# A transformer layer on eight cores: three of five one-by-one row sums of softmax are added by VectorE first

## The chip, the cores and the metric

The kernel runs on all eight NeuronCores of one Trainium2 chip. Every core runs the same program on its own quarter of one batch row; no data passes between cores. The metric is device time in microseconds of the slowest core.

## The reference, cut to what matters

A pre-norm decoder layer on x of shape (2, 2048, 512): self-attention with 16 heads of 32 and rotary positions, then a small gelu layer against 77 context rows, then a linear layer with sign weights, each with a residual. What matters here is the softmax of self-attention:

```python
scores = jnp.einsum('bhqd,bhkd->bhqk', Q, K) / jnp.sqrt(jnp.float32(DK))
attn = jax.nn.softmax(scores, axis=-1)
out = jnp.einsum('bhqk,bhkd->bhqd', attn, V)
```

The kernel divides late: it sums exp(score − maximum) over the 2048 keys (the *row sums*), sums exp times V in the same way, and divides the second by the first at the end.

## The kernel before, in words

**Units, steps, tiles.** A core owns 512 queries and all 2048 keys. A first part (`project`, up to about 172 us) makes Q, K and V. The second part (`attend`) works in 8 *units*: 2 halves of 256 queries times 4 chunks of 4 heads. A unit runs over 16 *key tiles* of 128 keys, one per *step*; `NSTEP` is 128. I call the steps of a unit 0 to 15, and those of the next unit 16, 17, 18. A tile's scores lie transposed: 128 keys on the partitions, 4 heads x 256 queries = 1024 columns.

**One step on TensorE** (the stream in `@block.tensor` of `attend`): `scores(s, 0)` (two heads, line 978), then the uses of `STEP_USES[s]`, which in most steps is one block pair of scores for the *next* unit, from which VectorE takes the maxima (`Maxima.blocks`, line 280), then `scores(s, 1)`, then `values(s - 2)`: the products of exp with V of the tile of two steps ago (line 1000) and, for some tiles, its row sums (`row_sums`, line 987: a product with a matrix of ones into the upper half of bank `OV`). I call the block pair of line 280 in step k **M(k)**; it marks the step in the profile.

**ScalarE** evaluates exp in two halves per step from three score banks (`SC_BANKS`) into a ring of `NP` = 6 tiles (`pr`, line 1084). Exp of tile k overwrites tile k − 6, so it first waits until whoever sums tile k − 6 has read it: `ps_p` for tiles that GpSimd adds, `ps_d` for tiles that VectorE adds. TensorE may start the scores of half-step h only when the exp of half-step h − 3 has freed its bank.

**Who makes the row sums.** Tiles in `pool_tiles(u)` (11 of 16 in units 0 to 6) are added by GpSimd into `psum_p` (line 1212), 128x1024 elements at a time, and summed over keys by TensorE once per unit (the use `sum`, in step 5 of the next unit). Tiles in `dve_tiles(u)` are added by VectorE into `psum_d` (line 1124). All other tiles are summed by TensorE one by one. Before the change, `dve_tiles` is empty in units 0 to 6, and TensorE sums tiles 2, 5, 8, 11 and 14; in unit 7 VectorE adds six tiles.

**VectorE**, per step in this order: the uses of the step (maxima, `Maxima.reduce`, line 296, 128x1024 from PSUM, which frees one of the two ring slots that M needs), then `add_tile(s - 2)` where tile s − 2 is in `dve_tiles(u)[1:]`, then the work on the previous unit: `invert` in steps 10 and 12 (line 1133, reciprocals) and `multiply` in step 12 (line 1138, `aT`) for units 1 to 5, in steps 8 and 9 for units 6 and 7. `add_tile` adds the first two tiles of the tuple in one instruction, so a tuple of three tiles makes two instructions.

**GpSimd**, per step: the add of the step's tile if it has one, and `low` (line 1197) for the previous unit in step 14.

The waits that the change touches, in `values` (TensorE) and before exp (ScalarE):

```python
if k == KT - 1 and dve_tiles(u):
    pe.wait_ge(ps_d, adds_before(dve_tiles, u + 1))
    ins = row_sums(heads(psum_d[:, :]), OV, QH, False)

if s >= NP and (s - NP) % KT in dve_tiles((s - NP) // KT):
    act.wait_ge(ps_d, adds_done(dve_tiles, s - NP))
```

Bank `OV` is evacuated by ScalarE (line 1062) after the last product of a unit. Keys of later units come by DMA from the SP queue (line 255) at a unit's start.

Of the kernel before, what the change touches and what calls it, by code (L numbers as in the profile page):

```python
# [51 lines left out]
NU = HALVES * CH  # L52
# [13 lines left out]

def dve_tiles(u):

    return () if u < NU - 1 else (2, 4, 6, 8, 10, 12)


def invert_at(u):
# [841 lines left out]
def attend(nc, sb, sem, ps, ident, v_all, mxs, stacks, ring, late, out):  # L914


    with ExitStack() as st:
# [24 lines left out]
        with nc.Block() as block:  # L942
# [21 lines left out]
            def _(pe):  # L964
# [26 lines left out]
                def values(s):  # L991
                    u, k = s // KT, s % KT
                    c = unit(u)[1]
                    p = [pr[:, s % NP, h // 2, (h % 2) * QH:(h % 2 + 1) * QH] for h in range(HC)]
                    if k == 0:
                        after(pe, od_ok, u)
                    pe.wait_ge(ex, 2 * s + 2)
                    for h in range(HC):
                        d0 = (c * HC + h) * DK
                        ins = pe.matmul(ps[h * DK:(h + 1) * DK, OV, 0:QH], v_all[:, k, d0:d0 + DK], p[h],  # L1000
                                        start=(k == 0), stop=(k == KT - 1), skip_group_check=True, tile_position=(0, h * DK))
                    if k not in pool_tiles(u) + dve_tiles(u):
                        ins = row_sums(p, OV, QH, False)
# [3 lines that stand above are left out]
                    if s == NSTEP - 1:  # L1007
                        pe.wait_ge(ps_p, adds_before(pool_tiles, NU))
                        ins = row_sums(heads(psum_p[:, u % 2, :]), OV, QH, False)
                    ins.then_inc(pv, 1)  # L1010
# [273 lines left out]
```

## Time and profile before

| | |
|---|---|
| time, median of 3 runs | 453.11 us (452.6 to 454.37) |
| span of the profiled execution, slowest core | 454.3 us; the slowest of the three runs took 454.37 |
| spans of the eight cores | 448.3 to 454.3 us |
| busy: TensorE, VectorE, ScalarE, GpSimd | 403.2, 323.4, 217.8, 285.0 us |
| length of a unit (M(0) to M(0), unit 4) | 293.06 to 321.32: 28.26 us |

Busy shares are means over stages with different limits: the projection, seven regular units, and an eighth unit with the rest of the layer. Matmuls are pipelined, so busy time of TensorE is best read as the distance from one M to the next.

### The profile page before, as it was taken

How to read it: one execution, taken by the hardware profiler on the slowest of the kernel's cores; microseconds unless marked ns; L12 is line 12 of the kernel's file. 1: busy time of each engine (PE TensorE's matmuls, PEld its weight loads, DVE VectorE, ACT ScalarE, POOL GpSimd, SP SyncE). 2: the span in 40 equal slices, each digit the busy share in tenths (PEclk: the TensorE clock that was granted, in tenths of full speed). 3: DMA queues.
4: the chain of work that ended last, by engine and by line, in shares of the span. 5: the costliest groups of instructions: out<-in, count | busy, mean ns of one | idle time of the engine just before them, and what ended most of it. 6: DMA issues, size and time to landing. Idle time of an engine off the chain costs nothing.

```text
span 454.3 us, 7323 instructions; the slowest of 8 cores (448.3 to 454.3 us)
## 1 busy us (share of the span) xinstructions
PE 403.2 (89%) x2881; PEld 174.0 (38%) x2881; DVE 323.4 (71%) x359; ACT 217.8 (48%) x373; POOL 285.0 (63%) x152
## 2 busy tenths in 40 slices
PE   0879599969959997999999999999999989979874
PEld 0544244524423433334344443444444434333341
DVE  3998896486406986565697887978868972598566
ACT  1517142413210235666567676676744758844131
POOL 1093855187950085698797888979867878855110
PEclk9998778878876887888899999999999999989899
DMA  8942338932499707909129064190730000000001
GB/s 209 281 164 70 75 111 101 165 88 87 87 122 124 198 25 93 216 0 127 15 34 108 2 93 47 31 112 2 96 44 2 1 2 2 1 0 15 33 1 47
DMA packets 18858, 34.44 MB, mean 76 GB/s; under 512 B 2219, under 2 KB 10683, under 8 KB 18184
## 3 DMA queue, kind: packets, MB, share of 16 engines
q1 hardware_dynamic: 18824, 33.98, 41.3%
q8 instruction: 23, 0.38, 0.4%
q14 instruction: 11, 0.09, 0.1%
HBM read 27.64 MB, written 6.29 MB: 75 GB/s over the span
## 4 chain that ended last, share of the span: by engine, by line
PE 38%; DVE 12%; DMA 6%; issue 3%; POOL 2%; SPq 1%; ACT 1%; DVEq 0%
PE ps L1000 10%; PE ps L978 10%; PE ps L280 8%; DMA ks<-k_scr 6%; PE ps L987 4%; DVE rmax L296 3%; PE ps L783 2%; DVE aT L1138 2%; PE ps L819 1%; DVE rc L1133 1%; DVE psum_d L1124 1%; SPq L255 1%; DVE y L900 1%; POOL psum_p L1212 1%; PE ps L1029 1%
## 5 line engine op out<-in xcount | busy, mean ns | idle before, releaser
L296 DVE TENSOR_REDUCE rmax<-ps 128x2 f32<-128x1024 f32 x128 | 155.7, 1223 | 67.3 <-PE ps L280 65.6
L1212 POOL TENSOR_TENSOR psum_p<-psum_p,pr 128x1024 f32<-128x1024 f32 x69 | 163.7, 2372 | 41.4 <-ACT pr L1084 37.5
L1084 ACT ACTIVATE pr<-ps 128x512 f32<-128x512 f32 x256 | 148.6, 597 | 78.0 <-PE ps L978 74.2
L978 PE MATMUL ps<-qs,ks 97*128 97x256 f16 x512 | 100.3, 284 | 2.5 <-POOL ones L1191 2.5
L280 PE MATMUL ps<-ks,qs 96*128 96x512 f16 x256 | 83.4, 410 | 7.5 <-DMA ks<-k_scr 5.7
L1000 PE MATMUL ps<-pr,v_all 128*32 128x256 f32 x1024 | 84.3, 403 | 0.2 <-ACT od L1062 0.2
L978 PEld LDWEIGHTS ps<-qs,ks 97*128 97x128 f16 x512 | 40.0, 99 | 86.7 <-issue 39.7
L547 PE MATMUL ps<-xT,wkT 128*128 128x512 f16 x192 | 51.6, 435 | 5.3 <-DVE xT L464 5.3
L561 PE MATMUL ps<-wvT,xT 128*128 128x512 f16 x192 | 56.2, 444 | 0.0
L547 PEld LDWEIGHTS ps<-xT,wkT 128*128 128x128 f16 x192 | 20.8, 109 | 34.6 <-issue 28.0
L280 PEld LDWEIGHTS ps<-ks,qs 96*128 96x128 f16 x256 | 25.2, 103 | 22.5 <-issue 7.3
L561 PEld LDWEIGHTS ps<-wvT,xT 128*128 128x128 f16 x192 | 21.3, 111 | 30.3 <-issue 30.3
L1000 PEld LDWEIGHTS ps<-pr,v_all 128*32 128x32 f32 x1024 | 20.4, 109 | 28.6 <-issue 17.1
L605 ACT ACTIVATE v_all<-ps 128x512 f32<-128x512 f32 x16 | 9.5, 594 | 45.2 <-PE ps L561 45.2
L528 PE MATMUL ps<-ident,xin 128*128 128x128 f32 x64 | 13.3, 360 | 18.9 <-DVE xin L456 18.9
L651 POOL TENSOR_TENSOR rstd<-var,power 128x4 f32<-128x4 f32 x4 | 5.4, 1346 | 35.5 <-DVE var L450 35.5
L593 ACT ACTIVATE raw<-ps 128x512 f32<-128x512 f32 x20 | 11.7, 595 | 31.8 <-PE ps L547 31.7
L697 POOL TENSOR_SCALAR wfT<-prod 128x2048 f16<-128x2048 f32 x1 | 7.1, 7104 | 29.8 <-DMA prod<-in_wf 29.8
L1212 POOL TENSOR_TENSOR psum_p<-pr 128x1024 f32<-128x1024 f32 x8 | 18.9, 2358 | 10.9 <-ACT pr L1084 10.9
L665 POOL TENSOR_TENSOR prod<-raw,tab 128x512 f32<-128x512 f32 x10 | 15.0, 1502 | 16.8 <-DMA tab<-in_sin 9.2
L475 DVE TENSOR_TENSOR prod<-prod 128x512 f32<-128x512 f32 x10 | 13.7, 1370 | 14.7 <-POOL prod L668 14.5
L987 PE MATMUL ps<-pr,ones 128*32 128x256 f32 x296 | 23.5, 390 | 0.0
(87 smaller groups left out, 399.6 us busy)
## 6 DMA issues: line engine op xcount, KB each, us to landing
ks<-k_scr SPq DMA_DIRECT2D x48, 256.0 KB, 9.8
k_scr<-pair SPq DMA_DIRECT2D x32, 128.0 KB, 2.1
xin<-in_x SPq DMA_DIRECT2D x3, 1024.0 KB, 11.1
qs<-q_scr SPq DMA_DIRECT2D x12, 128.0 KB, 8.1
xin<-in_x SPq DMA_DIRECT2D x4, 256.0 KB, 4.3
v_all<-in_wk SPq DMA_DIRECT2D x1, 1024.0 KB, 8.8
tab<-in_cos SPq DMA_DIRECT2D x4, 256.0 KB, 10.3
tab<-in_sin SPq DMA_DIRECT2D x4, 256.0 KB, 10.4
```

The source lines that it names most:

```text
L280: ins = pe.matmul(self.ring.ps[:, self.ring.bank(use) + i, :], self.stacks.qs[0:SR, f, c * HC + h, use.qt * P:(use.qt + 1) * P], self.stac ...
L296: dve.tensor_reduce(self.rmax[:, use.u % 2, use.h:use.h + 2, use.qt, use.kb], self.ring.slot(use), AX_X, ALU.max).then_inc(self.ring.freed, 1)
L475: dve.tensor_tensor(prod[:, p, RE, :], prod[:, p, RE, :], prod[:, p, OS, :], ALU.subtract).then_inc(re_ok, 1)
L528: ins = pe.transpose(ps[:, T_BANKS[c], t * P:(t + 1) * P], xin[:, n % 2, t, c * P:(c + 1) * P], ident[:, :])
L547: ins = pe.matmul(ps[:, into, :], wT[m][:, r, c, col:col + P], xT[:, k, n, c, :], start=(c == 0 and i == 0), stop=(c == CH - 1 and i == 2))
L561: ins = pe.matmul(ps[:, into, :], xT[:, r, n, c, t * P:(t + 1) * P], wT[2][:, k, c, :], start=(c == 0 and j == 0), stop=(c == CH - 1 and j ...
L665: pool.tensor_tensor(prod[:, p, ES, :], even, sin, ALU.mult).then_inc(es_ok, 1)
L978: ins = pe.matmul(ps[:, sc_bank(s, half), i * QH:(i + 1) * QH], ks[u % 3][:, h, k * P:(k + 1) * P], qs[:, f, c * HC + h, :], start=True, s ...
L987: ins = pe.matmul(ps[h * DK:(h + 1) * DK, bank, col:col + QH], ones[:, :], p[h], start=start, stop=start, skip_group_check=True, tile_posi ...
L1000: ins = pe.matmul(ps[h * DK:(h + 1) * DK, OV, 0:QH], v_all[:, k, d0:d0 + DK], p[h], start=(k == 0), stop=(k == KT - 1), skip_group_check=T ...
L1084: act.activation(pr[:, s % NP, half, :], ps[:, sc_bank(s, half), :], ACT.Exp, scale=SM_SCALE).then_inc(ex, 1)
L1212: pool.tensor_tensor(acc, first, pr[:, s % NP, :, :].rearrange("p a n -> p (a n)"), ALU.add).then_inc(ps_p, 1)
```

## The change

In units 0 to 6, tiles 8, 11 and 14 are taken from TensorE's one-by-one row sums and given to VectorE; after tile 15 TensorE sums what VectorE made in one group of products. Nothing else is edited; all that follows comes from code that already serves unit 7.

```diff
 def dve_tiles(u):
 
-    return () if u < NU - 1 else (2, 4, 6, 8, 10, 12)
+    return (8, 11, 14) if u < NU - 1 else (2, 4, 6, 8, 10, 12)
```

The function that now runs in every unit on VectorE:

```python
def add_tile(s):
    u, k = s // KT, s % KT
    i = dve_tiles(u).index(k)
    dve.wait_ge(ex, 2 * s + 2)
    if i == 1:
        after(dve, pv, KT * u)
        first = pr[:, (s - k + dve_tiles(u)[0]) % NP, :, :].rearrange("p a n -> p (a n)")
    else:
        dve.wait_ge(ps_d, adds_before(dve_tiles, u) + i - 1)
        first = psum_d[:, :]
    dve.tensor_tensor(psum_d[:, :], first, pr[:, s % NP, :, :].rearrange("p a n -> p (a n)"), ALU.add).then_inc(ps_d, 1)
```

## Rows read from the trace of the kernel before

**Rows 1.** The page: TensorE's busy time, and the chain that ended last.
```profile
PE 403.2 (89%) x2881; PEld 174.0 (38%) x2881; DVE 323.4 (71%) x359; ACT 217.8 (48%) x373; POOL 285.0 (63%) x152
...
PE 38%; DVE 12%; DMA 6%; issue 3%; POOL 2%; SPq 1%; ACT 1%; DVEq 0%
```

**Rows 2.** One unit: length, busy of PE, PEld, DVE, ACT, POOL (instructions), granted clock, DMA.
```profile
297.00:325.00 28.00, 27.78 (x273) 11.70 (x272) 22.90 (x22) 19.31 (x35) 23.91 (x12) 1.00 0.45 58
```

**Rows 3.** VectorE by line, 225 to 330: busy, mean ns, idle before and its releaser.
```profile
L296 DVE TENSOR_REDUCE rmax<-ps 128x2 f32<-128x1024 f32 x60 | 72.6, 1222 | 19.0 <-PE ps L280 19.0
```

**Rows 4.** Timeline of TensorE, steps 12 to 18 of unit 4: start, us, line.
```profile
314.40 0.60 PE L280 MATMUL ps<-ks,qs 96*128 96x512 f16 x2
...
315.95 0.60 PE L280 MATMUL ps<-ks,qs 96*128 96x512 f16 x2
...
317.15 0.61 PE L987 MATMUL ps<-pr,ones 128*32 128x256 f32 x8
...
317.93 0.60 PE L280 MATMUL ps<-ks,qs 96*128 96x512 f16 x2
...
319.77 0.60 PE L280 MATMUL ps<-ks,qs 96*128 96x512 f16 x2
320.21 0.38 PE L978 MATMUL ps<-qs,ks 97*128 97x256 f16 x2
...
324.85 0.60 PE L280 MATMUL ps<-ks,qs 96*128 96x512 f16 x2
```

**Rows 5.** Timeline of VectorE, unit 4, steps 12 to 16.
```profile
317.15 1.42 DVE L1138 TENSOR_TENSOR aT<-od,rc 128x256 f32<-128x256 f32 x1
318.50 4.69 DVE L296 TENSOR_REDUCE rmax<-ps 128x2 f32<-128x1024 f32 x4
```

**Rows 6.** VectorE's reciprocal in step 12: first and last of five such units.
```profile
230.92 0.94 DVE L1133 RECIPROCAL rc<-od 128x128 f32<-128x128 f32 x1
...
349.63 0.94 DVE L1133 RECIPROCAL rc<-od 128x128 f32<-128x128 f32 x1
```

**Rows 7.** Timeline of GpSimd, unit 4: adds of tiles 12 and 13, then 15.
```profile
315.93 4.87 POOL L1212 TENSOR_TENSOR psum_p<-psum_p,pr 128x1024 f32<-128x1024 f32 x2 [0.48 <-ACT pr L1084]
...
321.39 2.35 POOL L1212 TENSOR_TENSOR psum_p<-psum_p,pr 128x1024 f32<-128x1024 f32 x1
```

**Rows 8.** Timeline of ScalarE, unit 4: exp of tiles 14 and 15.
```profile
318.93 2.30 ACT L1084 ACTIVATE pr<-ps 128x512 f32<-128x512 f32 x4
```

**Rows 9.** Unit 7, where VectorE adds tiles already: VectorE's adds and GpSimd's beside them.
```profile
399.40 3.38 DVE L1124 TENSOR_TENSOR psum_d<-psum_d,pr 128x1024 f32<-128x1024 f32 x1
...
411.40 1.22 DVE L1124 TENSOR_TENSOR psum_d<-psum_d,pr 128x1024 f32<-128x1024 f32 x1
...
396.84 4.86 POOL L1212 TENSOR_TENSOR psum_p<-psum_p,pr 128x1024 f32<-128x1024 f32 x2
...
411.62 3.23 POOL L1212 TENSOR_TENSOR psum_p<-psum_p,pr 128x1024 f32<-128x1024 f32 x1 [6.14 <-ACT pr L1084]
```

**Rows 10.** Idle of TensorE in units 6 and 7, and the granted clock (column 1.00) behind one.
```profile
369.82 0.27 PE L290 MATMUL ps<-ident,m 128*8 128x128 f32 x1 [1.63 <-DVE m L299]
...
404.33 2.87 PE L819 MATMUL ps<-wfT,xT 128*128 128x512 f16 x8 [1.86 <-DVE xT L881]
...
404.00:406.00 2.00, 1.67 (x6) 0.72 (x7) 1.97 (x4) 0.00 (x0) 1.48 (x1) 0.77 0.00 0
406.00:408.00 2.00, 2.00 (x11) 0.66 (x11) 1.92 (x3) 0.33 (x1) 0.00 (x0) 0.50 0.00 0
408.00:410.00 2.00, 2.00 (x16) 0.79 (x9) 0.01 (x1) 1.17 (x3) 0.00 (x0) 0.88 0.00 0
```

**Rows 11.** Unit 0 and its end: a stretch's busy and clock, GpSimd's adds, M(18).
```profile
204.00:225.00 21.00, 21.00 (x181) 8.26 (x181) 13.21 (x13) 12.71 (x22) 16.70 (x8) 0.81 0.59 76
...
201.92 7.33 POOL L1212 TENSOR_TENSOR psum_p<-psum_p,pr 128x1024 f32<-128x1024 f32 x3
...
209.01 0.70 PE L280 MATMUL ps<-ks,qs 96*128 96x512 f16 x2
```

## Prediction

> **What bounds the kernel now.** I read the page first: TensorE is busy 89% of the span and has the largest share of the chain that ended last [rows 1]. The change touches only the seven regular units, so I then took one unit as a stretch of its own [rows 2]: TensorE is busy 27.78 of 28 us at full clock, but GpSimd 23.91 and VectorE 22.90. TensorE sets the pace there, with two engines close behind. Next the timeline of TensorE: a step without a row sum takes 315.95 − 314.40 = 1.55 us, one with a row sum 317.93 − 315.95 = 1.98 [rows 4]. A row sum thus costs 0.43 us on the path. VectorE needs 1.17 us per maxima block when blocks stand in line (4.69 for four [rows 5]) and is otherwise idle between blocks waiting for TensorE [rows 3]; that idle time is 0.32 us in a 1.55 us step. The reader should also see one place in each unit where VectorE already falls behind: in step 12 it makes a reciprocal and `aT` after its maxima, block 13 starts only at 318.50 though M(13) ended at 316.55, four blocks then stand in line [rows 5], and M(15) comes 1.84 after M(14) instead of 1.55 [rows 4]. Five units (1 to 5) have this place [rows 6].
>
> **What the change removes.** Three row sums of tiles 8, 11, 14 go, one group over `psum_d` comes: two groups less, 0.86 us per unit, at most 7 x 0.86 = 6.0 us in all, if everything added lay beside other work.
>
> **What it adds: the price of an add.** Two adds of 128x1024 on VectorE per unit, at steps 13 (tile 11, with tile 8 as its first operand) and 16 (tile 14). The same instruction runs in unit 7: 1.22 us alone, 3.38 when GpSimd is adding [rows 9]. The trace shows the mechanism [rows 9]. GpSimd's two adds end at 396.84 + 4.86 = 401.70, VectorE's at 399.40 + 3.38 = 402.78, so it made nothing until GpSimd's add in progress was over and ended 1.08 us behind it. The other way round, GpSimd's 411.62 add took 3.23 instead of 2.35, while VectorE's ran to 412.62. So the two engines' adds exclude each other, instruction by instruction. `aT`, 0.43 us of work, takes 1.42 [rows 5] for the same reason: it ends at 318.57, 0.27 behind the first add of GpSimd's pair. The lower bound of an add is 1.22, the upper 3.38; which value holds follows from where GpSimd stands.
>
> The Trainium skill ("SBUF — State Buffer", section "SBUF: two separate sides") says that VectorE instructions with two SBUF inputs and GpSimd share a port pair as an exclusive lock, held for the whole instruction; this speaks against the change, and the trace agrees. Taken to the letter, a blocked add would end its full 1.22 us after the holder, not 1.08, which by ten adds would make 1.4 us more than the sum below; the measured 1.08 is used.
>
> **Walk through unit 4** (other units: same pattern). Tile 8's sum is gone from step 10, so all that [rows 4, 5, 7, 8] show from step 11 on is 0.43 earlier, and from M(14) on 0.86.
>
> 1. M(14) at 317.93 − 0.86 = 317.07. `aT` ends at 318.57 − 0.43 = 318.14, maxima block 13 at 319.24. M(15) waits for that ring slot as before: 319.77 − 0.43 = 319.34.
> 2. The first add is asked for at 319.24. GpSimd is in the second add of its pair, which ends at 320.80 − 0.43 = 320.37 [rows 7]. The add ends 1.08 later: 321.45.
> 3. Exp of tile 14 overwrites tile 8 in the ring of six, so ScalarE must wait for this add. Before, exp 14 ran from 318.93 [rows 8]. Now it starts at 321.47, and its first half ends at 322.07.
> 4. Three score banks: `scores(15, 1)` needs that half. It would come 0.44 after M(15) (320.21 − 319.77 [rows 4]), at 319.78; it comes at 322.10. **First stall: 2.32 us.** Queued behind it on TensorE are `values(13)` and all of step 16. M(16) is at 319.34 + 1.55 + 2.32 = 323.21, M(17) at 324.76. Maxima blocks 14 and 15 end at 322.6 and 323.8, in time for both.
> 5. The second half of exp 15 ends near 323.8 (four halves of 0.575 from 321.47 [rows 8]), so GpSimd's add of tile 15 runs from about 323.9 to 326.25. VectorE finishes block 16 at 325.05 (M(16) ends at 323.81, plus 1.23) and asks for the second add: it ends at 326.25 + 1.08 = 327.33.
> 6. `values(15)` is done on TensorE 0.75 + 0.43 after M(17), at 325.94, and waits for that add until 327.35. **Second stall: 1.4 us.** Queued behind it are step 18 and, through the evacuation of `OV`, `values(16)`.
> 7. M(18) is at 324.76 + 1.55 + 0.43 (the group) + 1.4 = 328.14, against 324.85 [rows 4]: **3.3 us later**, with the three savings inside. What follows runs at the old pitch, as VectorE and GpSimd have caught up by then; the keys' loads land relatively earlier.
>
> **The sum.** Units 1 to 5: 5 x 3.3 = 16.5. Unit 0 has no reciprocals, and its clock is 0.81 of 2.4 GHz up to 225 us [rows 11], so a row sum is 0.43/0.81 = 0.53 there and VectorE's slack larger; the first add hides. GpSimd adds three tiles back to back from 201.92 [rows 11], and the second add meets the middle one: M(18) shifts between −1.1 (just ahead of it) and +0.8 (behind it); I take +0.8 as GpSimd is never free there. Unit 6 has no maxima to take and VectorE is mostly idle in it: −0.9. Then the clock. In the unit before, an idle of 1.63 on TensorE left it at full speed; one of 1.86 was followed by the low level, 1.2 GHz, for about 3.4 us (0.23, 0.50 and 0.12 of three stretches of 2 us lost, 1.7 us in all) [rows 10]. The first stall idles TensorE 322.10 − 319.94 = 2.16 us, nearer to the second of these. A fall costs 0 to 1.7 us a unit; as 1.4 of it would be spent in the second stall anyway, I take 0.5, five times: 2.5. Sum: 16.5 + 0.8 − 0.9 + 2.5 = **+18.9 us**. The profiled execution, 454.4 with next to nothing around its span, would become 473.3; its time is 1.3 above the median of 453.1, so the median becomes **472.0**.
>
> **The rivals.** Half a per cent, 2.3 us, is about what a measurement of this kernel tells from no change.
>
> - *No exclusion* (chance 0.08): each add takes 1.22. Then the first add ends at 320.46, the first stall is 1.3, the second 0.4, M(18) comes at 326.1 and a unit loses 1.25: 6.2 − 1.1 − 0.9 = +4.3, **457.4**. Against it: [rows 9].
> - *Only one of the stalls* (0.12): the second add slips in ahead of GpSimd's tile 15, because exp 15 is later than I have it. M(18) is then 1.9 late: 9.5 − 1.1 − 0.9, with the clock at 0 to 2.5: +7.5 to +10, **461 to 463**.
> - *The slack holds it all* (0.05, the other side): the ring of six covers the first add, so exp 14 is not held, and the saving stays: 453.1 − 6.0 = **447.1**. It decides if the first add ends before about 318.5, when exp 14 would start. For it: VectorE has some 5 us idle per unit [rows 2]. Against it: that idle lies before step 10; by step 13 VectorE is 1.95 us behind, and the ask itself comes at 319.24.
> - *Worse* (0.15): the clock falls at each stall without cover, 1.7 more twice a unit, or each add waits out a full GpSimd add (3.38). Five units x (3.3 + 3.4) − 0.1 = +33 at the most, +24 halfway: **477 to 486**.
> - *Mixed* (0.05): the gain in units 0, 6 and the loss elsewhere cancel to within half a per cent.
>
> My forecast, 466 to 477, has 0.55. The range leaves out the faster and mixed cases, most of no exclusion, and the worst end: **458 to 482**. Faster 0.05, same 0.05, slower 0.90.
>
> **What would show it.** In the profile after: `psum_d` adds in units 1 to 5 of more than 2 us each, ending 1.1 behind an end of a GpSimd add; exp 14 in each of those units released by VectorE; TensorE idle about 2.2 us ahead of `scores(15, 1)` and 1.4 ahead of the group over `psum_d`; a unit near 31.5 us instead of 28.26; unit 6 shorter by 0.9. The prediction is wrong if exp 14 is not held, if adds take 1.22 beside GpSimd's, or if the clock after the stalls stays at half for longer than before [rows 10].

## The result, and the profile after

The changed kernel takes 473.85 us (median of 4 runs, 473.31 to 475.19) against 452.96 for the kernel before on the same chip: ratio 1.047, 95% interval 1.0445 to 1.0496. That is 20.9 us slower; 18.9 were forecast, 472.0 in all. Times and ratios here leave out executions in a second, slower state of the chip (one each of tiles_8_11, tiles_0_1 and units_0_and_6, and two of the kernel before).

The page of the slowest core, busy time and chain, to be set beside [rows 1]:

```profile
PE 401.2 (85%) x2769; PEld 170.8 (36%) x2769; DVE 343.9 (73%) x373; ACT 216.9 (46%) x373; POOL 292.7 (62%) x152
...
PE 39%; DVE 15%; issue 5%; ACT 2%; POOL 1%; ACTq 0%; DVEq 0%; POOLq 0%
PE ps L978 11%; PE ps L1000 11%; PE ps L280 9%; DVE rmax L296 5%; DVE psum_d L1124 4%; PE ps L987 3%; DVE rc L1133 2%; PE ps L783 2%; PE ps L819 1%; ACT pr L1084 1%; DVE y L900 1%; PE ps L1029 1%; DVE y L904 1%; DVE stat L866 1%; DVE xr L864 1%
```

TensorE has 112 matmul records fewer (56 of 128x256, each recorded twice) and only 2 us less busy time; VectorE has 14 instructions and 20 us more; `psum_d` now stands in the chain.

Steps 14 to 18 of unit 4 on the slowest core. First TensorE (start, us, line, idle before and its releaser), to be set beside [rows 4]:

```profile
326.39 0.60 PE L280 MATMUL ps<-ks,qs 96*128 96x512 f16 x2
...
328.75 0.60 PE L280 MATMUL ps<-ks,qs 96*128 96x512 f16 x2 [0.65 <-DVE rmax L296]
331.61 0.61 PE L978 MATMUL ps<-qs,ks 97*128 97x256 f16 x2 [2.26 <-ACT pr L1084]
...
333.57 1.06 PE L280 MATMUL ps<-ks,qs 96*128 96x512 f16 x2
...
336.40 1.03 PE L280 MATMUL ps<-ks,qs 96*128 96x512 f16 x2
...
338.04 0.61 PE L987 MATMUL ps<-psum_d,ones 128*32 128x256 f32 x8
...
338.82 0.60 PE L280 MATMUL ps<-ks,qs 96*128 96x512 f16 x2
```

Then VectorE's two adds, GpSimd's adds (the first line holds those of tiles 10, 12 and 13, the last that of tile 15), and ScalarE's exp 14 and 15, which answer to [rows 5], [rows 7] and [rows 8]:

```profile
328.61 2.23 DVE L1124 TENSOR_TENSOR psum_d<-pr 128x1024 f32<-128x1024 f32 x1
...
335.81 1.22 DVE L1124 TENSOR_TENSOR psum_d<-psum_d,pr 128x1024 f32<-128x1024 f32 x1
...
322.41 7.35 POOL L1212 TENSOR_TENSOR psum_p<-psum_p,pr 128x1024 f32<-128x1024 f32 x3
...
333.10 2.34 POOL L1212 TENSOR_TENSOR psum_p<-psum_p,pr 128x1024 f32<-128x1024 f32 x1 [1.73 <-ACT pr L1084]
...
330.96 2.07 ACT L1084 ACTIVATE pr<-ps 128x512 f32<-128x512 f32 x4 [2.95 <-DVE psum_d L1124]
```

Read them in order of time. GpSimd's add of tile 13 ends at 322.41 + 7.35 = 329.76. VectorE's first add, started at 328.61, ends at 330.84, 1.08 behind it. Exp 14 starts 0.12 later, having waited 2.95 us for `psum_d`, and `scores(15, 1)` (331.61) has waited 2.26 for exp 14. That is the forecast first stall. The second is not there: the second add is asked for at 335.81, when GpSimd's add of tile 15 has been over since 335.44, and takes 1.22. What stands in its place is the clock. The next rows are stretches of the same unit: busy us of PE, PEld, DVE, ACT and POOL, then the granted clock, to be set beside [rows 10]:

```profile
328.00:331.00 3.00, 0.70 (x3) 0.11 (x2) 3.00 (x3) 0.05 (x2) 3.00 (x2) 0.91 0.00 0
331.00:333.00 2.00, 1.39 (x10) 0.34 (x10) 2.00 (x2) 2.00 (x4) 0.37 (x1) 0.50 0.00 0
333.00:335.00 2.00, 2.00 (x13) 0.75 (x9) 0.44 (x2) 0.62 (x2) 1.90 (x1) 0.50 0.95 162
335.00:337.00 2.00, 2.00 (x13) 0.77 (x13) 2.00 (x2) 0.95 (x2) 0.44 (x1) 0.50 1.08 131
337.00:339.00 2.00, 2.00 (x23) 0.84 (x21) 1.25 (x2) 1.12 (x3) 0.64 (x1) 0.93 1.07 129
```

At 0.50 (1.2 GHz) M(16) to M(17) takes 2.83 us instead of 1.55. Summed over these stretches the low level lasts about 6.8 us here; on core 2, same unit, 3.4 us, and on core 0 10.2 us. It is there in every one of units 1 to 5 on all eight cores.

Unit 0 makes no reciprocal and no `aT`. Six of eight cores have no first stall there, the clock is at 1.00 behind it, and on five cores the second stall appears. On the same core as above, VectorE's second add and TensorE at the group over `psum_d`:

```profile
202.95 2.23 DVE L1124 TENSOR_TENSOR psum_d<-psum_d,pr 128x1024 f32<-128x1024 f32 x1
...
205.24 0.64 PE L987 MATMUL ps<-psum_d,ones 128*32 128x256 f32 x8 [1.13 <-DVE psum_d L1124]
```

To compare kernels I take M(10) to M(18) of units 1 to 4, as the mean of eight cores, from each kernel's profiled execution:

| kernel | M(10) to M(18), us | time, us | ratio to before (95%) |
|---|---|---|---|
| before | 14.01 | 452.96 | |
| changed: tiles 8, 11, 14 | 18.27 | 473.85 | 1.047 (1.0445 to 1.0496) |
| fill_idle | 17.28 | 470.24 | 1.034 (1.028 to 1.0395) |
| no_pool_13 | 16.60 | 472.21 | 1.040 (1.0335 to 1.046) |
| ring_of_seven | 17.31 | 472.39 | 1.038 (1.034 to 1.043) |
| tiles_11_14 | 14.76 | 460.55 | 1.012 (1.0065 to 1.017) |
| tiles_8_11 | 18.92 | 479.99 | 1.051 (1.044 to 1.0585) |
| tiles_2_5_8 | 15.15 | 461.29 | 1.013 (1.008 to 1.0175) |
| tiles_0_1 | 14.56 | 458.32 | 1.006 (1.003 to 1.009) |
| units_0_and_6 | 13.95 | 457.60 | 1.005 (1.002 to 1.008) |

Beside the experiments the kernel before took 454.9 to 455.1, so ratios, not times, are to be compared. (They are not quotients of the medians shown.) In tiles_2_5_8 and tiles_0_1 an add stands ahead of M(10), where the second column does not see it: all of units 1 to 5, from M(0) of unit 1 to M(0) of unit 6, take 148.9 us before, 167.9 in the changed kernel, 163.7 in fill_idle, 153.0 in tiles_2_5_8 and 150.8 in tiles_0_1. In the runs listed by core the time is 1.7 to 2.0 us above the longest span, once 2.6 (473.31 and 471.5 for the profiled one after).

### The profile page after: what moved, and what is told of

The parts are those of the page before. It is cut to its first block, busy times and chain, and to the rows that moved or that the text cites. A ratio compares the mean times of both kernels' runs of the same rounds, so it can differ in the third digit from the quotient of the medians.

```text
span 471.5 us, 7126 instructions; the slowest of 8 cores (463.9 to 471.5 us)
## 1 busy us (share of the span) xinstructions
PE 401.2 (85%) x2769; PEld 170.8 (36%) x2769; DVE 343.9 (73%) x373; ACT 216.9 (46%) x373; POOL 292.7 (62%) x152
## 4 chain that ended last, share of the span: by engine, by line
PE 39%; DVE 15%; issue 5%; ACT 2%; POOL 1%; ACTq 0%; DVEq 0%; POOLq 0%
PE ps L978 11%; PE ps L1000 11%; PE ps L280 9%; DVE rmax L296 5%; DVE psum_d L1124 4%; PE ps L987 3%; DVE rc L1133 2%; PE ps L783 2%; PE ps L819 1%; ACT pr L1084 1%; DVE y L900 1%; PE ps L1029 1%; DVE y L904 1%; DVE stat L866 1%; DVE xr L864 1%
## 5 line engine op out<-in xcount | busy, mean ns | idle before, releaser
L978 PE MATMUL ps<-qs,ks 97*128 97x256 f16 x512 | 103.9, 291 | 15.7 <-ACT pr L1084 12.2
L280 PE MATMUL ps<-ks,qs 96*128 96x512 f16 x256 | 84.9, 416 | 12.2 <-DMA ks<-k_scr 8.0
L1000 PE MATMUL ps<-pr,v_all 128*32 128x256 f32 x1024 | 87.3, 415 | 0.2 <-ACT od L1062 0.2
L547 PE MATMUL ps<-xT,wkT 128*128 128x512 f16 x192 | 50.5, 428 | 8.3 <-DVE xT L464 8.3
L561 PE MATMUL ps<-wvT,xT 128*128 128x512 f16 x192 | 52.0, 418 | 0.0
L1000 PEld LDWEIGHTS ps<-pr,v_all 128*32 128x32 f32 x1024 | 20.8, 111 | 30.1 <-issue 22.8
L561 PEld LDWEIGHTS ps<-wvT,xT 128*128 128x128 f16 x192 | 20.2, 105 | 27.4 <-issue 17.0
L528 PE MATMUL ps<-ident,xin 128*128 128x128 f32 x64 | 14.4, 387 | 16.0 <-DVE xin L456 16.0
L600 ACT ACTIVATE pair<-prod 128x1024 f16<-128x1024 f32 x10 | 10.6, 1056 | 28.6 <-POOL prod L672 16.1
```

What stands on the lines that cost most here:

```text
L280: ins = pe.matmul(self.ring.ps[:, self.ring.bank(use) + i, :], self.stacks.qs[0:SR, f, c * HC + h, use.qt * P:(use.qt + 1) * P], self.stac ...
L528: ins = pe.transpose(ps[:, T_BANKS[c], t * P:(t + 1) * P], xin[:, n % 2, t, c * P:(c + 1) * P], ident[:, :])
L547: ins = pe.matmul(ps[:, into, :], wT[m][:, r, c, col:col + P], xT[:, k, n, c, :], start=(c == 0 and i == 0), stop=(c == CH - 1 and i == 2))
L561: ins = pe.matmul(ps[:, into, :], xT[:, r, n, c, t * P:(t + 1) * P], wT[2][:, k, c, :], start=(c == 0 and j == 0), stop=(c == CH - 1 and j ...
L978: ins = pe.matmul(ps[:, sc_bank(s, half), i * QH:(i + 1) * QH], ks[u % 3][:, h, k * P:(k + 1) * P], qs[:, f, c * HC + h, :], start=True, s ...
```

## The experiments

Theory: in units 1 to 5 the first add comes late, because VectorE is behind and GpSimd's add is in progress; exp 14 waits for it and TensorE idles; the clock then falls. Rivals are named with each run.

**fill_idle: is the clock a part of the loss?**

```diff
-    def blocks(self, pe, use):
+    def blocks(self, pe, use, repeats=1):
...
-        for i in range(2):
+        for i in [i for _ in range(repeats) for i in range(2)]:
...
-                        mxs.blocks(pe, use)
+                        mxs.blocks(pe, use, 6 if 1 <= s // KT <= 5 and s % KT == 15 else 1)
```

> The changed kernel, but in units 1 to 5 the block pair M(15) is computed six times over the same ring slot before it is signalled, which fills TensorE's idle ahead of scores(15, 1) with 2.2 us of products nobody needs; the output stays the reference's. Theory (the first stall lets the clock fall to 1.2 GHz, and the slow steps behind it cost about 2.2 us per unit and hide the second stall): granted clock 1.00 through these units, exp 14 still held by the first add, the second add now meets GpSimd's add of tile 15 and takes over 2 us, a second stall of about 1.4 us appears, M(10) to M(18) is 17.3 us against 13.99 before and 17.6 to 18.6 in the changed kernel, time 467 to 472. Rival (the clock costs nothing that the waits would not cost): 473 to 475. Rival (no second stall even at full clock): M(10) to M(18) 15.9, time 462 to 464.

TensorE and VectorE in unit 4 of one core, steps 15 to 18, and two stretches:

```profile
324.90 2.76 PE L280 MATMUL ps<-ks,qs 96*128 96x512 f16 x12 [0.65 <-DVE rmax L296]
327.76 0.39 PE L978 MATMUL ps<-qs,ks 97*128 97x256 f16 x2
...
328.88 0.60 PE L280 MATMUL ps<-ks,qs 96*128 96x512 f16 x2
...
330.43 0.60 PE L280 MATMUL ps<-ks,qs 96*128 96x512 f16 x2
...
332.75 0.64 PE L987 MATMUL ps<-psum_d,ones 128*32 128x256 f32 x8 [0.94 <-DVE psum_d L1124]
...
333.55 0.60 PE L280 MATMUL ps<-ks,qs 96*128 96x512 f16 x2
...
330.66 2.04 DVE L1124 TENSOR_TENSOR psum_d<-psum_d,pr 128x1024 f32<-128x1024 f32 x1
...
326.00:328.00 2.00, 1.90 (x10) 0.69 (x8) 2.00 (x2) 0.89 (x2) 1.52 (x1) 1.00 0.00 0
...
332.00:334.00 2.00, 1.25 (x13) 0.57 (x14) 1.83 (x2) 0.54 (x2) 2.00 (x1) 1.00 1.06 123
```

With the idle filled the clock stays at 1.00, step 16 takes 1.55 again, the second add meets GpSimd's (2.04) and the second stall is there: M(17) to M(18) is 3.12, 1.14 over the 1.98 of a step with a row sum. M(10) to M(18) is 17.2 in all eight cores in units 2 to 4, 3.2 above before; the walk gave 3.3. The changed kernel has 17.57 to 19.89 there. The filling itself costs nothing: `scores(15, 1)` comes 2.86 after M(15) here as in the changed kernel. So the clock costs 0.4 to 2.7 us a unit net of the second stall that it hides, and the intervals of the two ratios do not overlap. Shown.

**no_pool_13: is it GpSimd's add in progress?**

```diff
-    return (0, 1, 3, 4, 6, 7, 9, 10, 12, 13, 15) if u < NU - 1 else ...
+    return (0, 1, 3, 4, 6, 7, 9, 10, 12, 15) if u < NU - 1 else ...
...
-                    if k not in pool_tiles(u) + dve_tiles(u):
+                    if k not in pool_tiles(u) + dve_tiles(u) + ((13,) if u < NU - 1 else ()):
```

> The changed kernel, but GpSimd's add of tile 13 is left out in units 0 to 6 and nobody sums that tile (the row sums lack it). Theory (the first add is late because GpSimd's add of tile 13 is in progress): the first add takes 1.22 instead of 2.23, the first stall falls from 2.3 to about 1.3 us, the clock stays at 1.00, the second add still meets tile 15's add; a unit loses about 2.3 us: 462 to 466. Rival (VectorE simply has too much work in the unit, whatever GpSimd does): 471 to 475.

The first add, TensorE behind it and a later stretch in unit 4, then the first add in unit 0, all of one core:

```profile
328.44 1.22 DVE L1124 TENSOR_TENSOR psum_d<-pr 128x1024 f32<-128x1024 f32 x1
...
330.43 0.39 PE L978 MATMUL ps<-qs,ks 97*128 97x256 f16 x2 [1.24 <-ACT pr L1084]
...
331.00:333.00 2.00, 2.00 (x14) 0.73 (x6) 0.96 (x2) 1.44 (x3) 1.08 (x1) 0.53 0.74 137
...
199.53 4.09 DVE L1124 TENSOR_TENSOR psum_d<-pr 128x1024 f32<-128x1024 f32 x1
```

In the regular units the theory of the first add holds: 1.22, a stall of 1.24 where 1.3 was expected, 16.60 in place of 18.27. Two things were missed. The clock can fall even behind this shorter idle (0.64 us ahead of M(15) and 1.24 ahead of `scores(15, 1)`): of the 32 units behind the 16.60 (four on each of eight cores), 20 show a fall, and the 12 in which it stayed at 1.00 take 16.2 to 16.3, a loss of 2.2 where about 2.3 was expected. And unit 0 became slower: its first add took 4.1 to 4.9 on four cores, and M(10) to M(18) of unit 0 is 18.0 in the mean instead of 14.6 in the changed kernel. A part of that is not the add: the mean clock of unit 0 is 0.77 in this profile and 0.90 in the changed kernel's. The time, 472.2, lies outside the 462 to 466 expected, and the ratio alone would have spoken for the rival; the unit, not the time, answers the question.

**ring_of_seven: is the ring of exp tiles the whole cause?** The edit:

```diff
-NP = 6
+NP = 7
```

> The changed kernel with the ring of exp tiles one deeper (NP 7), so that exp 15, not exp 14, waits for the first add. Theory (two gates stand nearly together: exp 14 held until 321.5, and VectorE's maxima block 14, which comes after the add, holding M(16) until 322.65): exp 14 is not held by VectorE, the idle moves ahead of M(16) and shrinks from 2.3 to about 1.6 us, the clock stays up or falls in fewer units, a unit loses about 2.1 us: 461 to 466. Rival (the ring of six is the whole cause): 447 to 451. Rival (the ring plays no part): 472 to 475.

TensorE at M(15) and M(16) of unit 4, and the stretch behind:

```profile
330.17 0.61 PE L280 MATMUL ps<-ks,qs 96*128 96x512 f16 x2 [0.64 <-DVE rmax L296]
...
333.46 1.03 PE L280 MATMUL ps<-ks,qs 96*128 96x512 f16 x2 [1.57 <-DVE rmax L296]
...
334.00:336.00 2.00, 2.00 (x13) 0.50 (x12) 2.00 (x3) 0.60 (x1) 1.90 (x1) 0.50 1.12 131
```

The idle has moved from `scores(15, 1)` to M(16), released by VectorE's maxima, and shrank to 1.57 (1.6 expected). So two gates stand one behind the other, and opening one leaves most of the loss. The time, 472.39, lies outside the 461 to 466 expected and in the range of the rival that the ring plays no part; the moved idle speaks against that rival. What was missed is again the clock: it fell in 29 of the 32 units, and its mean over units 1 to 5 is 0.936, about the 0.931 of the changed kernel. The three units without a fall take 16.2, a loss of 2.2 where about 2.1 was expected. (Over the whole span the mean clock is 0.885 against 0.909; that difference lies ahead of unit 1.)

At full clock, then, a unit loses 3.2 us with both gates and GpSimd's add (fill_idle), 2.2 without the add of tile 13, and 2.2 with the deeper ring.

**tiles_11_14 and tiles_2_5_8: does the place matter?** The edits, one for each kernel:

```diff
-    return (8, 11, 14) if u < NU - 1 else ...
+    return (11, 14) if u < NU - 1 else ...
...
-    return (8, 11, 14) if u < NU - 1 else ...
+    return (2, 5, 8) if u < NU - 1 else ...
```

> dve_tiles (11, 14) instead of (8, 11, 14): one add per unit, at step 16, with the same distance of three tiles, the same ring of six and GpSimd's add of tile 15 in progress; TensorE sums tile 8 itself, so one group less than before instead of two. Theory (the place matters: VectorE is late in step 13 behind the reciprocal and aT, and caught up in step 16): the add takes over 2 us, exp 17 is held but TensorE waits under 1 us, the clock stays at 1.00, a unit loses about 0.3 us: 452 to 456. Rival (an add beside GpSimd costs its stall wherever it stands): about half of the changed kernel's loss, 460 to 465.

> dve_tiles (2, 5, 8): the same number of adds and groups, the same distance of three tiles, but the adds come at steps 7 and 10, where VectorE is not yet behind. Theory (an add costs by what VectorE owes at that place; a part of the cost is pushed on to steps 11 to 15, where VectorE then falls further behind): exp 8 held for a moment, stall under 1 us at step 9 and about 1 us each at steps 13 and 15, a unit loses about 1.3 us, ratio 1.010 to 1.020. Rival (two adds beside GpSimd cost the same wherever they stand): 1.040 to 1.050.

Of tiles_11_14: TensorE at M(15) and at the group, VectorE's add, and a stretch of unit 4.

```profile
323.16 0.61 PE L280 MATMUL ps<-ks,qs 96*128 96x512 f16 x2 [0.55 <-DVE rmax L296]
...
328.27 0.64 PE L987 MATMUL ps<-psum_d,ones 128*32 128x256 f32 x8 [0.62 <-DVE psum_d L1124]
...
326.49 1.73 DVE L1124 TENSOR_TENSOR psum_d<-pr 128x1024 f32<-128x1024 f32 x1
...
315.00:330.00 15.00, 13.76 (x133) 5.66 (x135) 14.29 (x13) 9.52 (x18) 11.87 (x7) 1.00 0.36 57
```

Same instruction, same distance in the ring, GpSimd busy beside it, and a unit loses 0.8 us instead of 4.3; the clock stays at 1.00. This is one add against two; tiles_8_11 below compares one with one. The add itself is also shorter, 1.73 where over 2 was expected. 0.3 lost a unit were expected: M(14) to M(15) is 2.26, not 1.84, as tile 11's row sum had been covering VectorE's lateness. Removing it gained nothing. The time, 460.55, missed the 452 to 456 expected and lies in the rival's range, but the kernel before took 2 us more beside it than when those ranges were set, and the loss by ratio, 1.2%, is a quarter of the changed kernel's 4.7%, not the half that the rival asks for. tiles_2_5_8 landed in its expected range, 1.013; in its units 2 to 4 the adds take 1.4 to 1.7, and the stalls at M(13) and M(15), 0.3 to 0.6 and 0.5, are about half of those expected.

**tiles_8_11: does the second add cost anything?** The edit:

```diff
-    return (8, 11, 14) if u < NU - 1 else ...
+    return (8, 11) if u < NU - 1 else ...
```

> dve_tiles (8, 11): only the first add, at step 13; TensorE sums tile 14 itself again. Theory (in the changed kernel the second add costs nothing, as the slow clock behind the first stall lets it meet no GpSimd add; the first stall and the clock are the whole loss): the first stall of 2.3 us and the fall of the clock stay, M(10) to M(18) is 17.5 to 20, at least as long as in the changed kernel, and the ratio to the kernel before is 1.042 to 1.055. Rival (each of the two adds costs its part): 1.025 to 1.035.

Without the second add M(10) to M(18) is 18.92, no shorter than the changed kernel's 18.27 (tile 14's row sum is back on TensorE), ratio 1.051. In the changed kernel the second add is free in units 1 to 5: the slow clock has already spent its stall.

Beside tiles_11_14 this is the plainest test of the place. Both have one add a unit, of two tiles, and leave TensorE the same number of groups; with the add at step 13 a unit loses 4.9 us, with the add at step 16 0.8. The place decides. That it is the reciprocal and `aT` that make VectorE late there is read from [rows 5] and from the missing first stall in unit 0; no run leaves them out.

**units_0_and_6: is the loss made in units 1 to 5 alone?**

```diff
-    return (8, 11, 14) if u < NU - 1 else ...
+    return (8, 11, 14) if u in (0, NU - 2) else () if u < NU - 1 else ...
```

> The change in units 0 and 6 alone, the two of the seven in which VectorE has no reciprocal and aT ahead of the first add in steps 10 to 12; units 1 to 5 as in the kernel before. Theory (the whole loss is made in units 1 to 5): ratio to the kernel before 0.995 to 1.005; unit 0 shorter by up to 1.2 us where the first add does not wait for GpSimd, longer by some 3 where it does. Rival (every unit loses its seventh of the 4.7%): 1.010 to 1.016.

1.005 (1.002 to 1.008), at the upper edge of what was expected and clear of the rival: about nine tenths of the loss is in units 1 to 5, but the two other units bring no gain. In unit 0 four cores of eight had M(10) to M(18) at 19.2 and three at 14.6 to 14.9 (15.2 to 15.5 in the kernel before on the cores whose clock rose at about the same time). VectorE's first add and GpSimd in unit 0 of a core of the first kind:

```profile
200.74 4.88 DVE L1124 TENSOR_TENSOR psum_d<-pr 128x1024 f32<-128x1024 f32 x1
...
200.74 1.49 POOL L734 TENSOR_SCALAR fsc<-fsc 128x512 f32<-128x512 f32 x1
202.21 8.11 POOL L1212 TENSOR_TENSOR psum_p<-psum_p,pr 128x1024 f32<-128x1024 f32 x3
```

The add waits out two GpSimd instructions: `fsc`, which starts in the same moment, and the add of tile 12 that follows it at once.

**tiles_0_1: a version meant to be faster.** Edits: `dve_tiles` is `(0, 1)`, `pool_tiles` is `(3, 4, 5, 6, 7, 9, 10, 12, 13, 14, 15)` in units 0 to 6.

> A version meant to be faster than both: VectorE adds tiles 0 and 1 (one add, at step 3, where GpSimd has ended the unit before and VectorE is not behind), GpSimd adds tiles 3, 4, 5, 6, 7, 9, 10, 12, 13, 14, 15 and so starts only after exp 4, TensorE sums tiles 2, 8 and 11 and one group: one group less than before. Theory (an add is free where GpSimd is idle and VectorE has idle time in the next steps, and tile 11's row sum is kept as it covers VectorE's lateness): the add takes 1.22, no stall of TensorE above those of before, 0.43 us less in each of seven units: ratio 0.990 to 0.996. Rival (GpSimd, now without a pause from tile 4 on, blocks VectorE's aT for longer or holds exp): 1.000 to 1.010.

VectorE's `aT` and add, then TensorE at M(15) of unit 3 and M(8) of unit 4, on one core:

```profile
290.59 2.17 DVE L1138 TENSOR_TENSOR aT<-od,rc 128x256 f32<-128x256 f32 x1
...
302.36 1.22 DVE L1124 TENSOR_TENSOR psum_d<-pr 128x1024 f32<-128x1024 f32 x1
...
293.96 0.60 PE L280 MATMUL ps<-ks,qs 96*128 96x512 f16 x2 [0.89 <-DVE rmax L296]
...
310.53 0.60 PE L280 MATMUL ps<-ks,qs 96*128 96x512 f16 x2 [0.81 <-DMA ks<-k_scr]
```

The add is free as meant (1.22), and the gain is lost to its rival: GpSimd, without pauses, holds `aT` for 2.17 us (1.42 before [rows 5]), M(15) comes later, and where it does not, the keys for the next unit hold M(8). 1.006 (1.003 to 1.009): a little slower than before, where 0.990 to 0.996 was meant.

## Why the prediction was right, and where it was not

- *The price of an add* (2.21, ending 1.08 behind GpSimd): the first add measured 2.23 in units 1 to 4 of the profile and 2.30 in unit 5. Right for the first add; the second met no add of GpSimd in most units (see below). The rule named from the Trainium skill ("SBUF — State Buffer", "SBUF: two separate sides"), an exclusive lock for the whole instruction, agrees: 1.22 without GpSimd's add of tile 13, 2.23 with it.
- *Steps 1 to 4, the first stall*: M(14) to M(15) 2.36 (2.27 forecast), TensorE idle 2.26 (2.16), exp 14 released by `psum_d`. Right. With one gate opened the idle that is left has the size expected before each run: 1.57 in ring_of_seven, 1.24 in no_pool_13.
- *Steps 5 and 6, the second stall of 1.4*: wrong in the changed kernel, where it is 0 in units 1 to 5. With the clock held it appears, at 1.14, and a unit loses 3.2 where the walk has 3.3. The walk took full clock for steps 15 to 17, and at half clock exp 15 and GpSimd's add end before VectorE asks.
- *The clock, 0.5 a unit*: mis-sized. It cost 1.0 a unit in the mean (18.27 − 17.28) beyond the second stall it hid. The low level lasted 3.4 to 10.2 us a unit instead of 3.4, so one of the prediction's own signs of being wrong, a clock at half for longer than before, came. That it falls was forecast from one idle of 1.86 on one core [rows 10], which was partly luck: in the same execution the same idle (1.85 to 1.86) was followed by a fall on only two of eight cores.
- *Units 1 to 5*: 19.0 forecast (16.5 + 2.5). The means of M(10) to M(18), after less before, are 4.0, 4.1, 4.6, 4.3 and 3.7 us: 20.8. With the clock held (fill_idle) the five lose 16.3, so the 16.5 stands and the clock is 4.5 in place of 2.5.
- *Unit 0, +0.8*: the profiles after and before, 14.56 against 15.73 in the mean, do not measure it, as the clock was at 1.00 there after and at 0.81 until 202 to 226 us before. Both cases of the forecast are in the profile after: a second add of 2.23 on five cores (14.9 to 15.1) and of 1.22 on three (13.5 to 14.1). That the first add hides is wrong where it takes 4.9, as on four cores in units_0_and_6; the bound of 3.38 for an add was too low.
- *Unit 6, −0.9*: where the clock holds, only about 0.3 is gained: behind step 13 ScalarE comes out of the gelu of the first half and makes five halves of exp without a pause, and TensorE, now earlier, idles 0.43 for it. (Maxima are taken in its steps 0 to 7, which the prediction left out; the adds come behind them.) From M(2) of unit 6 to the end takes 95.0 us in the mean, 94.6 before.
- *Around the span*: "next to nothing" was wrong. The time lies about 1.8 above the longest span, so the profiled execution before would stand near 456, not 454.4; the forecast of the median used differences and does not depend on it.

The near agreement of 18.9 and 20.9 is in part luck: the clock's term was half of what it cost, and ahead of unit 1 the profile after is 3.4 us shorter than the one before, 1.7 of it in the projection, which the change does not touch, with a clock that reached 1.00 earlier (158 to 176 us against 202 to 226).

## What to carry to other kernels

An engine with 5 us of idle time per 28 is not free at a given place: look at the step before, which work it still owes there, and which buffer the new instruction must release in time. Before moving an elementwise add of two SBUF operands to VectorE, see whether GpSimd is inside an instruction at that moment; here its price was at least that instruction's rest plus nearly its own time (2.23 for 1.22). A product of TensorE that only covered another engine's lateness was worth nothing when removed, and an idle of 2.26 us on TensorE cost 1.0 more in clock.

## What the runs showed of the hardware that was not expected

- The granted clock fell to 0.50 (1.2 GHz) behind an idle of 0.64 and one of 1.24 us with 0.6 us of work between them (no_pool_13, core 2, shown above), and in the same unit of the same execution core 0, with the same idles, kept 1.00:

```profile
328.92 0.39 PE L978 MATMUL ps<-qs,ks 97*128 97x256 f16 x2 [1.24 <-ACT pr L1084]
...
331.00:333.00 2.00, 1.97 (x22) 0.66 (x14) 2.00 (x2) 1.65 (x3) 1.77 (x1) 1.00 1.03 168
```

- The length of one idle did not settle it in the kernel before either. The idle of 1.63 that left core 2 at full clock [rows 10] was followed by the low level on core 1, which in turn kept 1.00 behind its idle of 1.85. Core 1:

```profile
367.84 0.27 PE L290 MATMUL ps<-ident,m 128*8 128x128 f32 x1 [1.63 <-DVE m L299]
...
370.00:372.00 2.00, 2.00 (x14) 0.66 (x13) 1.64 (x2) 1.09 (x2) 1.39 (x1) 0.50 0.04 8
```

- A VectorE add waiting for GpSimd does not always get its turn at the next end of a GpSimd instruction: 4.88 us in unit 0, past `fsc` and the whole add behind it (units_0_and_6). No core of the changed kernel's profile shows it, though its unit 0 runs the same program, so unit 0 can differ by some 4 us from one execution to another. Why it won the turn in the regular units and lost it here was not tried.
